# Attention scores of a fused transformer kernel: one float32 product, or three products of high and low parts

### What is the reference?

```python
q = l2norm(q) * qs
k = l2norm(k) * ksc
q, k = rotary_xpos(q, k)
...
sim = jnp.einsum('bhwid,bhwjd->bhwij', bq, bk)          # the scores
sim = jnp.where(mask, -jnp.finfo(sim.dtype).max, sim)
attn = jax.nn.softmax(sim, axis=-1)
out = jnp.einsum('bhwij,bhwjd->bhwid', attn, bv)
```

### What does the change do?

The transposed queries and keys (`qT`, `kT`) are each held as two float32r tiles. ACT copies all four tiles of a step out of PSUM as high parts, where DVE copied one of them before; DVE takes four subtractions for the low parts. Every score product is three products, pair by pair of heads. Two of the ten `down` products come between `scores_own(0)` and `scores_both(0)`. To make room, the last row block of the feed-forward low part is dropped from `u_lo`, which nothing read, and the raw output weights of layer 0 are loaded into `vs` instead of `kT`.

```diff
-        qT = sb("qT", [P, PAIRS, S])
-        kT = sb("kT", [P, PAIRS, S])
+        qT = [sb(f"qT_{n}", [P, PAIRS, S], F32R) for n in ("hi", "lo")]
+        kT = [sb(f"kT_{n}", [P, PAIRS, S], F32R) for n in ("hi", "lo")]
...
-                    for h in (2 * pair, 2 * pair + 1):
-                        r = slice(h % 2 * DH, h % 2 * DH + DH)
-                        mm(bank(h % SB)[:, 0:P], qT[r, pair, 0:P], kT[r, pair, 0:P], start=True, stop=True)
+                    for i, (a, b) in enumerate(((0, 0), (0, 1), (1, 0))):
+                        for h in (2 * pair, 2 * pair + 1):
+                            r = slice(h % 2 * DH, h % 2 * DH + DH)
+                            mm(bank(h % SB)[:, 0:P], qT[a][r, pair, 0:P], kT[b][r, pair, 0:P],
+                               start=(i == 0), stop=(i == 2))
...
-                    for h in (2 * pair, 2 * pair + 1):
-                        r = slice(h % 2 * DH, h % 2 * DH + DH)
-                        mm(bank(h % SB)[:, P:3 * P], qT[r, pair, P:S], kT[r, pair, :], start=True, stop=True)\
-                            .then_inc(s_mm2, 1)
+                    for i, (a, b) in enumerate(((0, 0), (0, 1), (1, 0))):
+                        for h in (2 * pair, 2 * pair + 1):
+                            r = slice(h % 2 * DH, h % 2 * DH + DH)
+                            last = mm(bank(h % SB)[:, P:3 * P], qT[a][r, pair, P:S], kT[b][r, pair, :],
+                                      start=(i == 0), stop=(i == 2))
+                            if i == 2:
+                                last.then_inc(s_mm2, 1)
...
-                    pe.wait_ge(q_done, s + 1)
-                    pe.wait_ge(k_done, T * s + 1)
+                    pe.wait_ge(q_low, T * s + 1)
+                    pe.wait_ge(k_low, T * s + 1)
                     pe.wait_ge(v_done, T * (s + 1))
                     scores_own(0)
-                    pe.wait_ge(q1_done, s + 1)
-                    pe.wait_ge(k_done, T * (s + 1))
+                    downs(2)
+                    pe.wait_ge(q_low, T * (s + 1))
+                    pe.wait_ge(k_low, T * (s + 1))
                     scores_both(0)
                     downs(5)
...
# ACT, order within a step
                 if la is not None:
-                    queries_T()
+                    queries_T(0)
...
                     gelu(4)
+                if la is not None:
+                    queries_T(1)
+                if lf is not None:
                     high_u(3)
                 if la is not None:
                     keys_T(1)
...
# DVE
-                def queries_T():
-                    dve.wait_ge(qk_tr, 2 * (T * s + 1) + 1)
-                    wait(dve, s_mm2, HEADS * s)
-                    V.tensor_copy(qT[:, :, P:S], bank(3).rearrange("p (c n) -> p c n", c=PAIRS)).then_inc(q1_done, 1)
+                def low_queries(t):
+                    dve.wait_ge(q_done, T * s + t + 1)
+                    V.tensor_tensor(qT[1][:, :, t * P:(t + 1) * P], bank(3 * t).rearrange("p (c n) -> p c n", c=PAIRS),
+                                    qT[0][:, :, t * P:(t + 1) * P].bitcast(F32), ALU.subtract).then_inc(q_low, 1)
+
+                def low_keys(t):
+                    dve.wait_ge(k_done, T * s + t + 1)
+                    V.tensor_tensor(kT[1][:, :, t * P:(t + 1) * P],
+                                    bank(3 * t + 1).rearrange("p (c n) -> p c n", c=PAIRS),
+                                    kT[0][:, :, t * P:(t + 1) * P].bitcast(F32), ALU.subtract).then_inc(k_low, 1)
...
                     scale_heads(1)
+                    low_queries(0)
                 if F:
                     gated(3)
+                if A:
+                    low_keys(0)
                 if F:
                     gated(4)
                 if A:
-                    queries_T()
+                    low_queries(1)
+                    low_keys(1)
                 if F:
                     gated(5)
                     high_last_u()
```

More of the change, by code:

```diff
@@ L160, in build @@
         u_full = [u_pair[:, 0, :], u_pair[:, 1, :], hn_flat[:, 0:S], hn_flat[:, S:2 * S]]
-        u = [sb(f"u_{n}", [P, HC, S], F32R) for n in ("hi", "lo")]
+        u = [sb("u_hi", [P, HC, S], F32R), sb("u_lo", [P, HC - 1, S], F32R)]
         assert W1C <= 3 * T * D and HC * D <= 4 * 3 * P
@@ L178, in build @@
         mid_neg, mid_shift = sem("mid_neg"), sem("mid_shift")
-        w2_copied = sem("w2_copied")
+        w2_copied, q_low, k_low = sem("w2_copied"), sem("q_low"), sem("k_low")
         b1_mm, b1_done, w1_scaled = sem("b1_mm"), sem("b1_done"), sem("w1_scaled")
@@ L237, in raws @@
             if l == 0:
-                return [turned[:].rearrange("p (k n) -> p k n", k=KC), kT[:],
+                return [turned[:].rearrange("p (k n) -> p k n", k=KC),
+                        vs[:].rearrange("p t (c n) -> p (t c) n", n=D),
                         arena[:, 0:8, :].rearrange("p (k i) n -> p k (i n)", k=KC)[:, :, 0:W1C],
@@ L880, in values @@
                     act.wait_ge(v_mm2, T * s + t + 1)
+                    if isinstance(s, int) and s == 0:
+                        act.wait_ge(wa_low, FIRST)
                     wait(act, pv_mm, HEADS * s)
@@ L898, in high_u, with queries_T @@
                     A(u[0][0:r, c, :], u_full[c % 4][0:r, :], ACT.Copy).then_inc(u_high, 1)
-                def queries_T():
-                    act.wait_ge(qk_tr, 2 * T * s + 1)
+                def queries_T(t):
+                    act.wait_ge(qk_tr, 2 * (T * s + t) + 1)
                     wait(act, s_mm2, HEADS * s)
-                    A(qT[:, :, 0:P], bank(0).rearrange("p (c n) -> p c n", c=PAIRS), ACT.Copy).then_inc(q_done, 1)
+                    A(qT[0][:, :, t * P:(t + 1) * P], bank(3 * t).rearrange("p (c n) -> p c n", c=PAIRS),
+                      ACT.Copy).then_inc(q_done, 1)
                 def keys_T(t):
-                    i = 0 if t == 0 else 3
                     act.wait_ge(qk_tr, 2 * (T * s + t) + 2)
-                    A(kT[:, :, t * P:(t + 1) * P], bank(i + 1).rearrange("p (c n) -> p c n", c=PAIRS),
+                    A(kT[0][:, :, t * P:(t + 1) * P], bank(3 * t + 1).rearrange("p (c n) -> p c n", c=PAIRS),
                       ACT.Copy).then_inc(k_done, 1)
```

### What did one profiled run look like?

The page is one execution under the profiler, slowest core; times in us unless marked ns, Lnnn a source line. Parts: engine busy times, 40 slices in busy tenths (PEclk is TensorE's granted clock), DMA queues, the critical chain, the costliest instruction groups (busy, mean ns, idle before and its releaser), DMA issues.

```text
span 784.1 us, 17018 instructions
## 1 busy us (share of the span) xinstructions
PE 724.1 (92%) x4952; PEld 601.3 (77%) x4952; DVE 501.3 (64%) x1426; ACT 493.7 (63%) x1321; POOL 456.3 (58%) x644
## 2 busy tenths in 40 slices
PE   5998996899999999999999898999999999999957
PEld 4886884787878787878787787878787878787847
DVE  1476666476767676757575876767676767676732
ACT  3556634348585858585858686858585858585742
POOL 1557666267665656565656375747474747474722
PEclk9999995689999999999999999999999999999988
DMA  5654451040101010101010101010101010101000
GB/s 145 229 182 144 124 187 53 1 167 32 41 2 41 0 40 0 40 0 40 0 40 0 40 3 54 2 54 0 54 0 54 0 54 0 54 0 41 2 28 14
DMA packets 32790, 38.41 MB, mean 49 GB/s; under 512 B 8476, under 2 KB 22896, under 8 KB 32752
## 3 DMA queue, kind: packets, MB, share of 16 engines
q1 hardware_dynamic: 32752, 37.95, 15.2%
HBM read 29.55 MB, written 8.39 MB: 48 GB/s over the span
## 4 chain that ended last, share of the span: by engine, by line
PE 65%; issue 11%; DVE 9%; POOL 7%; ACT 6%; DMA 1%; ACTq 0%; DVEq 0%; POOLq 0%; SPq 0%
PE ps L438 38%; PE ps L645 4%; PE ps L604 4%; PE ps L631 3%; POOL pr L1469 3%; PE ps L622 2%; PE ps L616 2%; ACT pr L917 2%; PE ps L431 2%; PE ps L649 1%; DVE hT_lo L1173 1%; PE ps L457 1%; PE ps L633 1%; PE ps L476 1%; PE ps L632 1%
## 5 line engine op out<-in xcount | busy, mean ns | idle before, releaser
L1469 POOL TENSOR_SCALAR pr<-pr,rl 128x128 f32<-128x128 f32 (+1 forms) x256 | 107.0, 430 | 84.0 <-DVE rl L1206 84.0
L917 ACT ACTIVATE pr<-sm,mn 128x128 f32<-128x128 f32 (+1 forms) x256 | 113.4, 447 | 8.0 <-DVE mn L1200 7.3
L438 PE MATMUL ps<-hT_hi,w_hi 128*128 128x256 f32 (+1 forms) x352 | 105.9, 301 | 3.3 <-DVE hT_lo L1173 1.4
L1200 DVE CUSTOM_DVE_ANT_0 sm<-ps,wmask 128x128 f32<-128x128 f32 (+1 forms) x256 | 80.2, 355 | 36.2 <-PE ps L622 33.6
L438 PE MATMUL ps<-hT_hi,w_lo 128*128 128x256 f32 (+1 forms) x352 | 100.2, 285 | 0.0
L438 PE MATMUL ps<-hT_lo,w_hi 128*128 128x256 f32 (+1 forms) x352 | 99.7, 283 | 0.0
L877 ACT ACTIVATE sqb<-ps 128x512 f32<-128x512 f32 x64 | 37.9, 595 | 95.9 <-PE ps L438 95.2
L1439 POOL TENSOR_TENSOR rn<-ss,nhalf 128x16 f32<-128x16 f32 x32 | 94.4, 2950 | 2.7
L438 PE MATMUL ps<-wqkv_hi,yT_hi 128*128 128x512 f32 x192 | 79.4, 413 | 3.2 <-DVE wqkv_lo L1085 2.6
L438 PE MATMUL ps<-wqkv_hi,yT_lo 128*128 128x512 f32 x192 | 76.3, 397 | 0.0
L438 PE MATMUL ps<-wqkv_lo,yT_hi 128*128 128x512 f32 x192 | 76.2, 397 | 0.0
(11 more groups left out here) (168 smaller groups left out, 2143.5 us busy)
## 6 DMA issues: line engine op xcount, KB each, us to landing
arena<-x SPq DMA_DIRECT2D x16, 256.0 KB, 3.1
ystream<-arena SPq DMA_DIRECT2D x16, 256.0 KB, 2.3
y_next<-ystream SPq DMA_DIRECT2D x16, 256.0 KB, 2.8
y_res<-ystream SPq DMA_DIRECT2D x16, 256.0 KB, 2.7
arena<-L_ffn_w SPq DMA_DIRECT2D x5, 640.0 KB, 4.8
arena<-ctx SPq DMA_DIRECT2D x8, 256.0 KB, 4.3
arena<-mask_BxSxS_ik SPq DMA_DIRECT2D x8, 256.0 KB, 3.4
xmid<-arena SPq DMA_DIRECT2D x8, 256.0 KB, 2.1
```

The costliest lines, as they stand in the source:

```text
L438: last = mm(out, lhsT(a), rhs(b), start=(start and i == 0), stop=(stop and i == 2))
L917: A(pr[:, h % NS, a:b], sm[:, h % NS, a:b], ACT.Exp, bias=mn[:, h, t:t + 1], scale=-1.0, accum_out=ls[:, h, t:t + 1]).then_inc(e_done, 1)
L1200: V.tensor_tensor_reduce(sm[:, h % NS, a:b], bank(h % SB)[:, a:b], wmask[:, a:b], 1.0, -NEG, ALU.add, ALU.min, mn[:, h, t:t + 1]).then_inc ...
L1469: G.tensor_scalar(pr[:, h % NS, a:b], pr[:, h % NS, a:b], rl[:, h, t:t + 1], 1.0, ALU.mult, ALU.mult).then_inc(pn_done, 1)
```

### What were the times without the change?

| | before |
|---|---|
| time, median of 3 (us) | 785.76 (782.4 to 786.08) |
| the profiled execution: its time, its span (us) | 785.9, 784.1 |
| mean granted TensorE clock | 0.963 |
| PE busy | 724.1 us, 92%, 4952 instructions |
| PE weight loads | 601.3 us, 77% |
| DVE busy | 501.3 us, 64% |
| ACT busy | 493.7 us, 63% |
| POOL busy | 456.3 us, 58% |
| chain that ended last | PE 65%, issue 11%, DVE 9%, POOL 7%, ACT 6%, DMA 1% |

### What was predicted before the run?

A step was taken as bound by PE up to the last `up` product, then by the loop over the heads. 785.8 + 10 (later loop start) + 12 (score products) gave about 808 us, 8 times in 10 between 794 and 832.

### Faster or slower?

New time over old: 1.0073, so slower.

| | before | after |
|---|---|---|
| time, median (us) | 785.02 (780.8 to 786.96, 14 runs) | 791.0 (785.68 to 794.86, 14 runs) |
| ratio to before | | 1.0073 (95%: 1.0049 to 1.0097) |
| span of the profiled execution (us) | 784.1 | 786.4 |
| mean granted TensorE clock | 0.963 | 0.966 |
| PE busy, instructions | 724.1 us, 4952 | 725.0 us, 5208 |

The kernel became slower, by about 6 us and not by the 22 us that were forecast. PE has 256 instructions more and is busy for only 0.9 us more; DVE is busy for 26 us more, the 48 passes that it gained.

What follows compares the result with a forecast made beforehand.

Steps and rivals of the forecast that it cites:

- Slower, because the work ahead of the loop grows and nothing is taken off the path: Whole kernel: nothing on the path is removed, so about 808 us from 785.8; slower by over 0.5% given chance 0.85.
- The first exponential comes 0.65 us later in a step: Start of the loop over heads: ACT's longer copies and three more DVE passes delay it 0.65 us a step.
- counter-case: PE and loop start: passes overlap fully, PE gains 0.1 to 0.2 us a pair, `down` products hide the start; 779 us.
- That delay is worth 10 us in 16 steps: Start of the loop over heads: 0.65 us later in each of 16 steps adds 10 us to the kernel.
- The products cost PE 0.8 us a step, 12 us in all: Score products on PE: weighing overlap of the two heads against none gives 0.8 us a step, 12 us.
- the two heads overlap, nothing changes: Score products of a pair on PE: if both heads still overlap, the pair's 0.86 us does not change.
- they don't, 0.7 us a pair: Score products on PE: without overlap twelve products take about 1.5 us, 0.7 more for each of four pairs, 2.8 a step.
- Products of 128 columns may be no faster in float32r than in float32: Score products on PE: if no faster than float32 passes, a pair goes over 2 us and the time towards 835.
- The strongest way to the other side, 779 us: PE and loop start: three passes beat the float32 product, `down` products hide the start; faster by over 0.5% given 0.08.

### Why was the forecast wrong?

The main cause of the measured outcome: the low parts of the second keys would be ready too late for the first `scores_both`, so the change puts two of the ten `down` products between the scores of 128 columns and those of 256, and PE then needs about 0.36 us more in each step for the same work ahead of the scores of the second pair of heads. With these two products moved and nothing else but the form of the products, the kernel took 1.0078 times the time of before and 39.53 us a step, exactly the step of the changed kernel; with the form of the products alone it was 39.17 us, and before it was 39.10 us. Over six steps the means are 39.04 us before, 39.13 us with the form of the products, 39.48 us with the two moved as well, and 39.48 us with the whole change.

The two products also stand in front of the first full row of scores and delay the loop over the heads (row minimum, exponential, normalisation, transpose) by 0.58 us, but the step doesn't follow the start of the loop. With the two `down` products left in their old place and all else as changed, the first exponential came 0.19 us sooner than in the changed kernel and the step was 0.55 us longer. In both the step ended 14.51 us behind the start of the second pair. What takes PE the 0.36 us is read from the trace and no run isolates it: PE changes twice more between scores and `down` products, and the first `down` pass behind scores is followed after 0.22 us, where the others are 0.12 us apart.

It is a cheap price: in that run with the two in their old place PE stood still for 0.7 us in each step for DVE's last low pass, and the kernel took 797.8 us. So the low passes are why the products had to be moved, and the moved products are what is paid.

Point by point:

- *Slower, because the work ahead of the loop grows and nothing is taken off the path.* The direction was right. The time rose by 0.73%, from 785.0 to 791.0 us, with 0.44 us in each full step.
- *The first exponential comes 0.65 us later in a step, because ACT has one more copy and DVE three more passes.* The size was nearly right (0.58 us) by luck, as the reason was not the one that acts. With the two `down` products as the only change to the order the first exponential came as late as with the whole change (24.79 and 24.80 us), though no copy and no pass had moved; with the two put back in their old place, the copy and the passes alone moved it by 0.39 us (24.61 for 24.22). ACT's copy by itself moved it by 0.37 us and made a step 0.16 us longer, but added nothing once the `down` products stood ahead. DVE's low passes cost nothing then either: without them, but with the copy and the early `down` products, the step was 39.50 us and the time 1.0081 times that of before. The forecast never priced the moved `down` products, though the diff showed them; it had them only in its counter-case, as something that hides the delay.
- *That delay is worth 10 us in 16 steps.* Too much, and it took the start of the loop for what sets the step. The second pair started 0.37 us later (25.02 and 24.65 us from the store), and the rest of the step after the first exponential fell from 14.88 to 14.73 us. 0.44 us in thirteen steps are 5.7 us.
- *The products cost PE 0.8 us a step, 12 us in all.* This is the step that failed. It was the middle between "the two heads overlap, nothing changes" and "they don't, 0.7 us a pair". The first is what the chip did: a pair took 0.89 us after and 0.86 us before, and with only the products changed the kernel took 1.0002 times the time of before (0.9979 to 1.0026) and 0.09 us more a step. The other case was priced well: with both heads put on the same rows a pair took 1.58 us and the kernel 825.4 us. Here the choice could have been made from the kernel before. Its first scores of a pair were four instructions, two for each head, in 0.49 us in all, where the median of one is 0.37 us. Four in a line, each started 0.1 us behind the one ahead (an estimate; passes of 256 columns start 0.12 us apart), would have taken about 0.7 us.
- *Products of 128 columns may be no faster in float32r than in float32, then a pair goes over 2 us.* Not so. Three float32r products of 128 columns took 0.39 us for both heads, where the one float32 product took 0.33 us; three of 256 columns took 0.50 us for 0.53 us. Together that is the 0.03 us by which the pair grew.
- *The strongest way to the other side, 779 us, if the products overlap and the `down` products hide the start.* The overlap came, the gain of 0.1 to 0.2 us a pair didn't, and the `down` products hid PE's wait for the low part while they took more time of PE themselves.

The row of the kernel before that gives the length of one such instruction (shortest, median and longest in ns):

```profile
L616 PE MATMUL ps<-kT,qT x256: 271/373/579, 127.3 to 743.6; 64*128 64x128 f32 x128
```

The Trainium skill, page "TensorE: Matmul & The Clock Gate", section "Part 3: Packing small matmuls — row/col tiling", says that matmuls on different row groups run at the same time and start about 4 ns apart. The traces agree that they run at the same time: the row of two products takes 0.33 us where one takes 0.32 us, and 0.43 us once both use the same rows.

What stays open: the time of the kernel with only ACT's copy added (1.0066) lies above what its steps account for (0.16 us each, some 2.5 us or 0.3%; the lower end of the interval is 1.0033). Its trace was taken in the fastest of its eight runs (783.05 us, the median is 786.72 us), at a granted clock of 0.971 where the others had 0.963 to 0.967. The part of a run ahead of the steps also differs between traces (the first store of a step at 155.8 us there, at 158.6 to 160.7 us in all others but the one with both heads on the same rows, 163.3 us). The ranking of causes goes by the steps of the traces, each read from one execution.

### What carries over to other kernels?

When operands are split into high and low parts, the three products can cost about as much as the float32 product they replace, as those of two heads on different rows did here (0.89 for 0.86 us a pair); what is paid is the chain copy, subtract, product in front of the first one. Filling the hole with other work of the same engine was right (it saved 0.55 us a step), but it isn't free even where filler and hole are both 0.7 us: the same products took PE 0.36 us longer in the new order. So price a moved product at the places where it is taken out and put in, and look for the point of the step behind which all kernels take equally long; here that point, and not the first late instruction, went with the length of the step. And when a forecast averages over "they overlap" and "they don't", look for the row that decides it: the duration of a group of instructions against that of one.

### What did the runs show of the hardware?

- Two heads on rows 0-63 and 64-127 ran side by side even where the program has all three products of one head before those of the other: each product of the second head started with that of the first (x2 in 0.33 us), and the pair took 0.89 us in both orders. The Trainium skill, page "TensorE: Matmul & The Clock Gate", section "Part 3: Packing small matmuls — row/col tiling", says that matmuls start and end strictly in program order; this trace shows otherwise for products on different rows, and the measurement decides.
- For the scores, a float32r product of 128 columns took nearly as long as one of 256 columns: 0.11 and 0.12 us from start to start (583.42 to 583.53, and 583.81 to 583.93). Halving the columns saved 0.01 us.
- Going from products on 64 rows to products on 128 rows and back took time of its own: 0.22 us from the first pass behind the change to the next, and 0.21 us from the last pass to the scores, where passes of one kind start 0.12 us apart. Two more changes in a step went with 0.36 us more for the same products.
- The granted clock fell to a mean of 0.67 in a stretch of the step that changes the layers in the kernel before, and stayed at 1.00 in the same stretch after; the step was 0.88 us shorter there, where other steps grew by 0.44 us. PE had waited 2.40 us for normalised probabilities (POOL) just before the clock fell; in the kernel after it waited as long at the same place, and the clock stayed. Why it fell in one and not in the other is open.
